# A two-layer graph network on 100,000 nodes: all gathers of layer 0 ahead of all scatters, and an index-only first block

**Profiler page.** The page is one execution under the profiler, slowest core; times in us unless marked ns, Lnnn a source line. Parts: engine busy times, 40 slices in busy tenths (PEclk is TensorE's granted clock), DMA queues, the critical chain, the costliest instruction groups (busy, mean ns, idle before and its releaser), DMA issues. The chain is left out here.

```text
span 4985.2 us, 79782 instructions
## 1 busy us (share of the span) xinstructions
PE 3959.0 (79%) x20337; PEld 2768.3 (56%) x20337; DVE 2625.0 (53%) x7776; ACT 2217.9 (44%) x4505; POOL 3686.8 (74%) x4373
## 2 busy tenths in 40 slices
PE   1542222466899979899898888884999999999997
PEld 1432222465566658888887778872444444444443
DVE  2110000344799953333333332335899999998997
ACT  0100000000688853222222222222888888888887
POOL 2777777770799987777777777773777777777777
PEclk9655555899999989889889998986999999999999
DMA  7611111799788854333333333432344443434342
GB/s 258 254 49 45 45 44 58 248 331 304 250 287 285 288 177 137 122 123 123 123 123 123 123 123 120 125 102 90 121 136 137 137 135 135 135 135 135 135 136 88
DMA packets 452982, 753.42 MB, mean 151 GB/s; under 512 B 127128, under 2 KB 140020, under 8 KB 452888
## 3 DMA queue, kind: packets, MB, share of 16 engines
q1 hardware_dynamic: 355806, 571.87, 34.6%
q0 software_dynamic: 63168, 117.46, 7.9%
q10 hardware_dynamic: 33914, 62.97, 3.4%
HBM read 504.46 MB, written 259.46 MB: 153 GB/s over the span
## 5 line engine op out<-in xcount | busy, mean ns | idle before, releaser
L818 POOL TENSOR_TENSOR n_norms_root<-n_norms_spread,half 128x12 f32<-128x12 f32 x205 | 467.2, 2279 | 357.4 <-DVE n_norms_spread L808 357.4
L1623 PE MATMUL n_lin_p<-n_hT,Wf_s 128*128 128x512 f32 x1568 | 706.1, 593 | 1.9 <-ACT n_hT L1645 1.9
L1603 PE MATMUL n_lin_p<-n_act_T,Wf_s 128*128 128x512 f32 x1568 | 703.3, 591 | 3.5 <-DVE n_wT L1679 3.5
L1659 ACT ACTIVATE n_act_T<-n_lin_p,bf_col 128x512 f32<-128x512 f32 (+1 forms) x784 | 537.3, 686 | 290.5 <-PE n_lin_p L1623 288.6
L662 PE MATMUL l_total<-l_rows,l_same 128*128 128x128 f32 x784 | 189.2, 418 | 510.5 <-issue 494.2
L446 POOL DMA_INDIRECT l_rows<-in_x,idx_cols x392 | 399.7, 1020 | 197.9 <-issue 197.6
L446 POOL DMA_INDIRECT e_xs<-x,e_idx x392 | 403.4, 1029 | 125.2 <-issue 116.0
L441 POOL DMA_INDIRECT agg<-l_sums,idx_cols x392 | 404.8, 1033 | 119.4 <-issue 117.6
L441 POOL DMA_INDIRECT agg<-e_att,e_idx x392 | 389.7, 994 | 124.7 <-issue 119.1
L1402 POOL DMA_INDIRECT e_xd<-x,e_idx x392 | 392.9, 1002 | 119.6 <-issue 119.6
L662 PEld LDWEIGHTS l_total<-l_rows,l_same 128*128 128x128 f32 x784 | 164.6, 311 | 545.3 <-issue 540.7
(11 more groups left out here) (233 smaller groups left out, 9974.2 us busy)
## 6 DMA issues: line engine op xcount, KB each, us to landing
n_agg<-agg SPq DMA_DIRECT2D x390, 256.0 KB, 3.5
l_x<-in_x SPq DMA_DIRECT2D x195, 256.0 KB, 4.1
l_agg<-agg SPq DMA_DIRECT2D x195, 256.0 KB, 4.0
n_x<-in_x SPq DMA_DIRECT2D x195, 256.0 KB
x<-n_o ACTq DMA_DIRECT2D x195, 256.0 KB
e_x_rows<-x SPq DMA_DIRECT2D x195, 256.0 KB
skipped<-e_skip SPq DMA_DIRECT2D x195, 256.0 KB, 3.4
n_x<-x SPq DMA_DIRECT2D x195, 256.0 KB, 2.7
```

Of the source, the lines that this page charges most:

```text
L818: pool.tensor_tensor(n.root[:, u], n.spread[:, u], by_kind(half), ALU.pow).then_inc(n.root_ready, 1)
L1603: mm = pe.matmul(lin2_p[:, 0:t * p], Wf2_s[:, f, :], act_T[:, ub % 2, f, 0:t * p], start=(f == 0), stop=(f == F - 1))
L1623: pe.matmul(lin1_p[:, f, 0:t * p], Wf1_s[:, f * D:(f + 1) * D], hT[:, ub % S, 0:t * p], start=True, stop=True).then_inc(lin1_ready, 1)
L1659: act.activation(act_T[:, ub % 2, f, 0:t * p], lin1_p[:, f, 0:t * p], ACT.Gelu, bias=bf1_col[:, f:f + 1]).then_inc(gelu_ready, 1)
```

**Timings so far.**

- time, median of 3 runs: 4987.85 us (4985.41 to 4994.66)
- the profiled execution: 4986.99 us, of which the span is 4985.2 us
- busy: PE, DVE, ACT, POOL: 3959.0, 2625.0, 2217.9, 3686.8 us
- moved by DMA in the span: 753.42 MB, mean 151 GB/s
- moved from 1010 to 1060 us: 334 GB/s, DMA share 0.98, 37 GpSimd instructions

**Reference program.**

```python
def layer0(x, src, dst, W1, b1, gamma, beta, W2, b2, eps):
    agg = segment_sum(x[src], dst, num_segments=N)
    h = ((1.0 + eps) * x + agg) @ W1.T + b1
    mean, var = h.mean(axis=0), square(h - h.mean(axis=0)).mean(axis=0)
    h = relu(gamma * (h - mean) * rsqrt(var + 1e-5) + beta)
    return h @ W2.T + b2

x = _layernorm(x + layer0(x, src, dst, ...))
x = _layernorm(x + layer1(x, src, dst, edge_attr, ...))   # attention over the edges, then a feed-forward part
```

**Modification.** The first block keeps only the index loads, the row arithmetic, the transposed index tables and a few constants. Weight loads, the tables of the joins, the split biases and the transposed weights move into the loops over the batches of the next block: ScalarE issues two weight loads a batch, SyncE issues one part of the zeros a batch and the small transfers between. GpSimd issues all 98 batches of gathers, then all 98 of scatters. The sums of each batch are stored to a new table in DRAM out of 12 buffers, and read back into 16 others before their scatter. The join rows are scattered after scatter batch 6.

```diff
-KEEP = 48
+SUMS = 12
+BACK = 16
...
+    sums_out = nc.dram_tensor("sums_out", [NB, P, T, D], F32).ap()
...
                 @block.sync
                 def _(sp):
-                    sp.wait_ge(s_mem, 3)
-                    for tile_, dram, off in ((dst_i, dst, 0), (next_i, dst, 1), (src_i, src, 0)):
+                    for n, (tile_, dram, off) in enumerate(((src_i, src, 0), (dst_i, dst, 0), (next_i, dst, 1))):
+                        sp.wait_ge(s_mem, n + 1)
...
-    JOIN_AT = NB - KEEP + 6
+    JOIN_AT = 6
...
-                for i in range(NB + KEEP):
-                    if i < NB:
-                        if i >= S:
-                            pool.wait_ge(total_ready, i - S + 1)
-                        for t in range(T):
-                            gather_rows(pool, rows[:, i % S, t, :], x, idx_cols[:, i, 0, t:t + 1].bitcast(U32),
-                                        last_row).then_inc(gathered[i % S], 16)
-                    b = i - KEEP
-                    if b == 0:
-                        for n in range(3):
-                            pool.wait_ge(s_zero[n], len(range(n, NZ, 3)) * 16)
-                    if b >= 0:
-                        pool.wait_ge(sums_ready, b + 1)
-                        for t in range(T):
-                            scatter_rows(pool, agg, idx_cols[:, b, 2, t:t + 1].bitcast(U32), sums[:, b % KEEP, t, :],
-                                         last_row).then_inc(scattered[b % S], 16)
+                for i in range(NB):
+                    if i >= S:
+                        pool.wait_ge(total_ready, i - S + 1)
+                    for t in range(T):
+                        gather_rows(pool, rows[:, i % S, t, :], x, idx_cols[:, i, 0, t:t + 1].bitcast(U32),
+                                    last_row).then_inc(gathered[i % S], 16)
+                for n in range(3):
+                    pool.wait_ge(s_zero[n], len(range(n, NZ, 3)) * 16)
+                for b in range(NB):
+                    pool.wait_ge(reloaded[b % S], (b // S + 1) * 16)
+                    for t in range(T):
+                        scatter_rows(pool, agg, idx_cols[:, b, 2, t:t + 1].bitcast(U32), sums_back[:, b % BACK, t, :],
+                                     last_row).then_inc(scattered[b % S], 16)
                     if b >= S - 1:
                         pool.wait_ge(scattered[(b + 1) % S], (b - S + 1) // S * T * 16 + T * 16)
                         pool.sem_inc(batches_in, 1)
                     if b == JOIN_AT:
+                        pool.wait_ge(s_rowi, 16)
                         pool.wait_ge(s_rows, 1)
...
             @block.sync
             def _(sp):
-                for z in range(z_first, NZ):
-                    zero_part(sp, z)
                 for i in range(NB):
+                    if i < NZ:
+                        zero_part(sp, i)
...
                     sp.wait_ge(sums_ready, i + 1)
                     if i >= S:
                         sp.wait_ge(sided[i % S], i // S * 32)
+                        sp.wait_ge(kept[i % S], i // S * 16)
                     for end, p in enumerate((0, P - 1)):
-                        sp.dma_start(side_rows(side, i, end), sums[p:p + 1, i % KEEP]).then_inc(sided[i % S], 16)
+                        sp.dma_start(side_rows(side, i, end), sums[p:p + 1, i % SUMS]).then_inc(sided[i % S], 16)
+                    sp.dma_start(sums_out[i], sums[:, i % SUMS]).then_inc(kept[i % S], 16)
...
+                def reload(b):
+                    act.wait_ge(kept[b % S], (b // S + 1) * 16)
+                    if b >= S:
+                        act.wait_ge(reloaded[b % S], b // S * 16)
+                    if b >= BACK:
+                        act.wait_ge(scattered[b % S], (b - BACK) // S * T * 16 + T * 16)
+                    act.dma_start(sums_back[:, b % BACK], sums_out[b]).then_inc(reloaded[b % S], 16)
+
+                for i in range(NB):
+                    with nc.allow_non_contiguous_dma(reason="vectors of 128, once"):
+                        for to, frm in loads[2 * i:2 * i + 2]:
+                            act.dma_start(to, frm).then_inc(s_w, 16)
+                    act.wait_ge(total_ready, i + 1)
+                    b = i - SUMS
+                    if b >= 0:
+                        act.wait_ge(kept[b % S], (b // S + 1) * 16)
+                        act.wait_ge(sided[b % S], (b // S + 1) * 32)
+                    act.activation(sums[:, i % SUMS], cols(total[:, i % 2]), ACT.Copy).then_inc(sums_ready, 1)
+                    if 0 <= b < BACK:
+                        reload(b)
+                for b in range(BACK, NB):
+                    reload(b)
...
+                    if i == 12:
+                        item_tables(dve)
+                    if i == 20:
+                        bias_parts(dve)
...
```

More of the change, by code:

```diff
@@ L113, in build @@
     NZ = N // ZC
-    Z_FIRST = min(10, NZ)
-    assert NB > KEEP + 2 * S
+    assert NB > BACK + 2 * S
     agg = nc.dram_tensor("agg", [N, D], F32).ap()
@@ L169, in build @@
         need = keep("need", [1, NG], I32)
+        edge_i = keep("edge_i", [NB, NG], I32)
         W1T = keep("W1T", [D, D])
@@ L196, in build @@
         head_of = keep("head_of", [H, D])
+        dst_f = keep("dst_f", [NB, T, P])
+        brk = keep("brk", [NB, T, P + 1])
+        ends = keep("ends", [NB, T, 2])
+        weights = [W1, W2, Wq, Wk, Wv, Wskip, Wf1, Wf2, We, bk, bv, b2, bq, bskip, bf2, g1, b1, gamma, beta, eps,
+                   bf1, g2, b2n]
         with ExitStack() as part:
@@ L201, in sb @@
                 return part.enter_context(nc.sbuf_tensor(name, shape, dt))
-            def ps(name, shape):
-                return part.enter_context(nc.psum_tensor(name, shape, F32))
             dst_i = sb("dst_i", [NB, B], I32)
@@ L208, in build @@
             src_i = sb("src_i", [NB, B], I32)
-            dst_f = sb("dst_f", [NB, T, P])
             next_f = sb("next_f", [NB, T, P])
@@ L213, in build @@
             eq = sb("eq", [NB, T, P])
[L214 to L233, removed]
+            turn = part.enter_context(nc.psum_tensor("turn", [P, 3, 512], F32))
+            s_mem, s_idx = sem("tables_cleared"), sem("indices_in")
             s_id0, s_id, s_ho = sem("ident_zero"), sem("ident_ready"), sem("head_of_steps")
             s_f, s_eq, s_brk = sem("indices_float"), sem("row_steps"), sem("breaks_ready")
[L236 to L239, removed]
+            s_turn = sem("turned")
             tail = NB - 1
@@ L309, in _ @@
                     pool.memset(head_of[:], 1.0).then_inc(s_ho, 1)
-                    pool.iota(edge_i[:], [[B, NG]], base=B, channel_multiplier=0).then_inc(s_edge, 1)
                     pool.wait_ge(s_id0, 1)
@@ L320, in _ @@
                                        pattern=[[-1, D]], channel_multiplier=C).then_inc(s_ho, 1)
+                    pool.iota(edge_i[:], [[B, NG]], base=B, channel_multiplier=0)
                 @block.vector
                 def _(dve):
+                    dve.memset(src_i[:], 0).then_inc(s_mem, 1)
                     dve.memset(dst_i[:], PAD).then_inc(s_mem, 1)
                     dve.memset(next_i[:], PAD).then_inc(s_mem, 1)
-                    dve.memset(src_i[:], 0).then_inc(s_mem, 1)
-                    dve.memset(zeros[:], 0.0).then_inc(s_zset, 1)
+                    dve.memset(brk[:], LOW).then_inc(s_mem, 1)
+                    dve.memset(zeros[:], 0.0)
                     dve.memset(onesB[:], 1.0)
@@ L330, in _ @@
                     dve.memset(root_d[:], float(D) ** 0.5)
-                    dve.memset(brk[:], LOW).then_inc(s_mem, 1)
                     dve.wait_ge(s_idx, (6 if tail else 3) * 16)
@@ L351, in _ @@
                                       ALU.is_equal).then_inc(s_eq, 1)
[L352 to L368, removed]
-                       .then_inc(s_item, 1)
@@ L370, in _ @@
-                    dve.wait_ge(s_item, 3)
-                    dve.tensor_scalar(count_item[:, 1:NI:2], same_item[:, 1:NI:2], -1.0, 1.0, ALU.mult, ALU.add)\
-                       .then_inc(s_item, 1)
-                    dve.tensor_copy(key_skip[0:1, NI - 1:NI], key_b[0:1, NI - 1:NI]).then_inc(s_v, 1)
-                    dve.scalar_tensor_tensor(out=key_skip[0:1, 0:NI - 1], in0=same_item[0:1, 1:NI],
-                                             scalar=float(SKIP), in1=key_b[0:1, 0:NI - 1],
-                                             op0=ALU.mult, op1=ALU.add).then_inc(s_item, 1)
@@ L377, in _ @@
-                    dve.wait_ge(s_item, 5)
-                    dve.wait_ge(s_v, 1)
-                    dve.tensor_copy(key_skip_i[:], key_skip[:]).then_inc(s_item, 1)
-                    dve.wait_ge(s_w, 16 * 33)
-                    dve.tensor_scalar(eps1[:], eps1[:], 1.0, None, ALU.add).then_inc(s_v, 1)
-                    left = bias[:, 0:3, :]
-                    for r in range(3):
-                        for t in range(T):
-                            last = dve.tensor_copy(part_b[:, :, r, t, :], left)
-                        last.then_inc(s_bp, 1)
```

(192 more changed lines are left out.)

**Predicted.** GpSimd's issue was to bound layer 0's sums: start at 25 us plus 1052 ends at 1077, plus about 17 of tail gives 1094 instead of 1250, 156 us less. Predicted kernel: 4832 us, between 4795 and 4875.

**Effect.** The edit saved 3.3% of the run time.

The changed kernel takes 4827.0 us (median of 4 executions, 4823.41 to 4828.13) against 4987.96 us before: a ratio of 0.9674, 95% interval 0.9657 to 0.9691, or 161 us less. The prediction was 4832 us, between 4795 and 4875. In the profiled executions the span went from 4985.2 to 4826.3 us, and the last h of layer 0 came 156.7 us sooner (1250.1 to 1093.4 us); the remaining 2 us of the span lie behind it (times of an h are the start of its instruction).

What follows compares the result with a forecast made beforehand.

Steps and rivals of the forecast that it cites:

- What bounds the stage: Layer 0's sums: GpSimd's issue of gathers and scatters, unchanged at 1052 us, sets the end; reading needs only 339 us.
- The main cause: Layer 0's sums: an earlier first gather and joins after seven scattered batches end the stage 156 us sooner.
- The start of the gathers: First block: index loads 10 us, row arithmetic 6, copies 3, a few for the block's end; first gather about 25 us.
- The tail after the scatters: End of layer 0's sums: finished-batch count lags three batches, six groups at 1.74 us, plus landing and product: about 17 us.
- the stored sums: Layer 0's sums: 25.7 MB each way moves while GpSimd issues and costs nothing unless it slows GpSimd.
- The feared outcome: Stores, reloads and agg reads choke layer 0's scatters to 2.0 us each; kernel near 5090 us; chance of slower 0.04.

**Why the prediction was right, and where two of its steps were not.**

- **What bounds the stage: right.** The prediction said that GpSimd's unbroken issue of 392 gathers and 392 scatters would stay at 1052 us and would now set the end, since the reads of x and agg could run under the scatters. Measured: 1049 us, from the first gather at 38.25 us to the end of the last scatter's issue at 1087.2 us. The reads, 339 us long before, with the DMA engines 98% busy from 1010 to 1060 us, now waited for GpSimd's count of finished batches 68 times, 141 us in all. With 58 MB of transfers left out beside the scatters, the DMA rate from 700 to 1000 us fell from 285 to 159 GB/s and the kernel did not get faster (4831.2 us).

- **The main cause: right.** The prediction said that the gain comes from two ends, the join rows after seven scattered batches and an earlier first gather. The early join rows let reading start at 603.0 instead of 908.1 us (at 643.3 us without the short first block), and the 118 us that it used to run on after the last scatter shrank to 7. With the join rows put back behind 56 batches, and all else of the change in place, reading began at 859 us, the last h came at 1207.4 instead of 1093.4 us, and the kernel took 4942.7 us. That one position holds 116 of the 161 us. The change without its short first block, and with the zeros issued one part a batch, took 4873.0 us: 114 us from the order, 46 us from the short first block.

- **The start of the gathers: the direction right, the size off.** The prediction took 10 us for the index loads alone, about 15 us for the steps behind them, and the first gather at about 25 us; it laid the late indices of the kernel before to the zeros and weights ahead of them. Alone, the loads still took 25.8 us (the first issued at 1.48 us, the last in at 27.32 us). The steps behind them took 11 us, and the first gather came at 38.25 us, 13 us late. The loads of 97 rows moved a flat 24 GB/s at a DMA share of 0.06, the share of one busy engine of sixteen. Cut into 96 rows and 1 row, they ran at a share of 0.55, the indices were in at 6.5 us, the first gather started at 17.4 us, and the kernel took 4811.1 us. The Trainium skill says in "DMA: Bandwidth & Descriptors", section "Why a DMA increments its semaphore by 16 and not by 1", that a transfer is spread over the largest number of engines up to 16 that divides its slowest dimension, on both sides. By that rule 97, a prime, gets one engine and 96 gets sixteen. The traces agree: a share of 0.06 is one engine of sixteen, and 0.55 takes at least nine.

- **The tail after the scatters: off the other way.** The prediction took 17 us: the count of finished batches would lag by three batches, which leaves six groups at 1.74 us each, and then come a landing and a product. It was 6 us from the end of the last scatter's issue, 1087.2 us, to the last h at 1093.4 us. GpSimd's last three counts (L448) and the reads of agg after the last of them show why, beside the last scatter and the last additions in the timeline:

```profile
L448 POOLq EVENT_SEMAPHORE  x3: 17/17/17, 1079.7 to 1089.0; - x3
```

```profile
L505 SPq DMA_DIRECT2D l_agg<-agg x3: 327/328/332, 1089.1 to 1090.9; - x3
```

```profile
1086.24 0.98 POOL L324 DMA_INDIRECT agg<-l_sums_back,idx_cols  x1 [0.30 <-issue]
...
1091.84 2.02 DVE L638 SCALAR_TENSOR_TENSOR l_h<-l_x,eps,l_agg 128x512 f32<-128x512 f32 x3 [2.22 <-DMA l_agg<-agg]
```

  The counts of the last three batches came at 1079.7, 1084.9 and 1089.0 us, each 1.8 to 2.8 us after the issue of that batch's last scatter had ended: the lag is a landing, not three batches. So three reads of agg were left, not six groups. The last read of x had been issued at 1081.55 us, and the three reads followed each other at 0.92 us instead of 1.74. The 6 us are 1.8 us to the last count, 1.9 us to the last read, and 2.5 us to its h.

- **Partly luck.** The start was 13 us late; GpSimd's 3 us and the tail's 11 us early cancelled that. The predicted end of 1094 us and the measured 1093.4 us agree by more than the steps earned.

- **What the prediction did not see.** It priced the stored sums at nothing unless they slow GpSimd, since they move while it issues. That holds only because the zeros are issued one part a batch. In the change without its short first block, with 40 parts of zeros ahead of the stores on SyncE, the 12 buffers filled and one gather waited 22.9 us; that kernel took 4894.6 us, and 4873.0 us with the zeros spread.

- **The feared outcome did not come.** A scatter at 2.0 us each would have made the kernel slower. Scatters kept 1032 ns of busy time and 0.3 us between them. Beside the reads they took 0.05 us more each than without, 18 us in all, and the trace puts this on scatters that began while VectorE was adding a group.

**What to carry to other kernels.**

When one engine's issue is the floor of a stage, look for the work that follows its last instruction, and ask what the first piece of that work waits for. Here the same 784 gathers and scatters, put in an order that frees the first read 265 us sooner (643.3 instead of 908.1 us, the short first block left out), hid a 118 us tail. A detour with fewer buffers (12 and a store instead of 48) also shortens how long its queue may be blocked, so spread bulk transfers between the stores. When the floor's own instruction has a few long instances, look at what the other engines were doing when those began.

**What the runs showed of the hardware.**

- Loads of 97 rows moved 24 GB/s at a DMA share of 0.06, the share of one busy engine of sixteen. As 96 rows and 1 row, they moved 150 GB/s at 0.55. The load of the short last row, whose issue took 7.70 us behind the second and the third load of 97 rows, took 0.25 us behind the split ones:

```profile
3.25 0.25 SPq L234 DMA_DIRECT2D dst_i<-in_dst  x1
```

- A scatter's rate hardly depends on the DMA traffic: 224 issued in 300 us beside 159 GB/s, 226 beside 285 GB/s.
- In the changed kernel a scatter that began while VectorE added x and agg into an h took up to 1.50 us and, when it took over 1.02 us, ended 0.85 to 0.86 us after the addition; one that did not took 0.98 us. Seventeen gathers that began while VectorE built the 0/1 matrix (l_same) kept their 1.01 us.
- TensorE's granted clock over the reads was 0.67 on average from 700 to 1000 us, a mix of its two levels, 1.2 and 2.4 GHz, where the engine now pauses between groups (190 us busy of 300); it was 0.94 from 1000 to 1100 us in the reads before. A product matmul took 378 ns in the mean, 301 before. TensorE was still idle for 110 of those 300 us while the reads waited for the scatters, so no time is seen to be lost by it.
